# A decoder layer: VectorE clips and rounds the second step's context tile after the step's maxima have been copied to rows

**Profile.** How to read it: one execution, slowest core, us unless ns; L and a number is a source line. 1 busy time by engine, 2 the same in 40 slices (tenths; PEclk the granted TensorE clock), 3 DMA queues, 4 the chain that set the end, 5 groups by cost and what they waited for, 6 DMA issues and landing times.

```text
span 778.1 us, 11949 instructions
## 1 busy us (share of the span) xinstructions
PE 733.1 (94%) x3567; PEld 538.8 (69%) x3576; DVE 479.3 (62%) x852; ACT 428.4 (55%) x925; POOL 200.6 (26%) x149
## 2 busy tenths in 40 slices
PE   6979999999999999999999997889999977999996
PEld 5758668767767767766866842367767656788884
DVE  5957557556656656755755753456776777566554
ACT  5448668668668667767766885543434471212111
POOL 6160240230230330330420000033433374122111
PEclk9989999999999999999999986899999998999999
DMA  9646435435445444444443764273454121122101
GB/s 298 184 126 203 111 86 192 112 94 182 110 113 161 113 126 145 115 146 124 109 116 80 217 182 153 77 243 137 151 183 151 56 83 55 60 76 93 70 28 54
DMA packets 55553, 99.45 MB, mean 128 GB/s; under 512 B 11104, under 2 KB 22112, under 8 KB 54624
## 3 DMA queue, kind: packets, MB, share of 16 engines
q1 hardware_dynamic: 55232, 98.65, 41.5%
q10 hardware_dynamic: 288, 0.39, 0.2%
HBM read 56.54 MB, written 16.91 MB: 94 GB/s over the span
## 4 chain that ended last, share of the span: by engine, by line
PE 61%; issue 16%; DVE 8%; POOL 5%; DMA 4%; SPq 3%; ACT 2%; POOLq 0%; DVEq 0%; ACTq 0%
PE bank L457 36%; PE bank L518 8%; PE bank L544 8%; PE bank L558 6%; POOL xb L1093 2%; DVE st L1306 2%; SPq L233 1%; POOL mv L1043 1%; DMA ctx_scratch<-ctxs 1%; PE bank L476 1%; DMA xres<-in_x 1%; DMA w_raw<-in_wqkv 1%; DVE x1s L1404 1%; PE bank L672 1%; POOL xres L1038 1%
## 5 line engine op out<-in xcount | busy, mean ns | idle before, releaser
L800 ACT ACTIVATE probs<-bank 128x512 f32<-128x512 f32 x256 | 154.6, 605 | 126.3 <-PE bank L544 123.4
L1230 DVE TENSOR_REDUCE m_col<-bank 128x1 f32<-128x512 f32 x256 | 172.5, 686 | 78.4 <-PE bank L518 77.9
L805 ACT ACTIVATE bank<-bank,m_col 128x512 f32<-128x512 f32 x256 | 171.5, 670 | 19.3 <-DVE m_col L1230 18.6
L457 PE MATMUL bank<-big_hi,w_hi 128*128 128x512 f32 x384 | 157.6, 410 | 6.0 <-DVE big_lo L1123 6.0
L457 PE MATMUL bank<-big_lo,w_hi 128*128 128x512 f32 x384 | 153.5, 400 | 0.0
L457 PE MATMUL bank<-big_hi,w_lo 128*128 128x512 f32 x384 | 152.1, 396 | 0.0
L544 PE MATMUL bank<-qp,kp 98*128 98x512 f32 x256 | 108.2, 424 | 0.4 <-ACT probs L800 0.4
L518 PE MATMUL bank<-kp,qp 96*128 96x512 f32 x256 | 105.7, 413 | 2.1 <-ACT bank L805 2.1
L457 PEld LDWEIGHTS bank<-big_hi,w_hi 128*128 128x128 f32 x384 | 73.9, 192 | 24.6 <-DVE big_lo L1123 6.0
L1027 POOL TENSOR_SCALAR c_raw<-c_raw,sc 128x1024 f32<-128x1024 f32 x16 | 19.2, 1202 | 258.4 <-DMA c_raw<-in_ctx 252.3
L457 PEld LDWEIGHTS bank<-big_hi,w_lo 128*128 128x128 f32 x384 | 73.4, 191 | 17.2
(11 more groups left out here) (137 smaller groups left out, 1003.0 us busy)
## 6 DMA issues: line engine op xcount, KB each, us to landing
w_raw<-in_wqkv SPq DMA_DIRECT2D x7, 1536.0 KB, 7.6
c_raw<-in_ctx SPq DMA_DIRECT2D x16, 512.0 KB, 4.0
qp<-q_hi SPq DMA_DIRECT2D x128, 64.0 KB, 2.0
kp<-k_hi SPq DMA_DIRECT2D x124, 64.0 KB, 2.0
big_raw<-in_xT SPq DMA_DIRECT2D x16, 256.0 KB, 5.3
qp<-q_lo SPq DMA_DIRECT2D x64, 64.0 KB, 2.0
c_scratch<-c_q SPq DMA_DIRECT2D x16, 256.0 KB, 2.2
r_all<-r_scratch SPq DMA_DIRECT2D x64, 64.0 KB, 2.0
```

Source lines behind the costliest of these rows:

```text
L457: mm = nc.tensor.matmul(dst, lhs[a], rhs[b], start=(k == 0 and n == 0) if first is None else False, stop=(k == last_k and n == 2))
L800: nc.scalar.activation(probs[:, j, t, :], bank(ST0 + i % 2), ACT.Exp).then_inc(sem["exp_ok"], 1)
L805: nc.scalar.activation(bank(MAX[n % 3]), bank(MAX[n % 3]), ACT.Exp, bias=m_col[:, n:n + 1], accum_out=l_col[:, 1 - par, n:n + 1]).then_inc ...
L1230: nc.vector.reduce_max(m_col[:, n:n + 1], bank(MAX[n % 3]), AX, negate=True).then_inc(sem["rowmax"], 1)
```

**Timings so far.**

- time, median of 3 runs: 778.13 us (776.52 to 780.59)
- profiled execution: its own time, its span: 779.85 us, 778.1 us
- TensorE busy in the span: 733.1 us (94%)
- VectorE busy: 479.3 us (62%)
- ScalarE busy: 428.4 us (55%)
- GpSimd busy: 200.6 us (26%)
- mean granted TensorE clock: 0.97

**Reference program.**

```
x = layernorm(x + attention(x))                 # 32 heads of 32, x is 2 x 512 x 1024
x = layernorm(x + fake_quant(x) @ fake_quant(ctx_4096))
x = layernorm(x + base(x) + top-2 LoRA experts(x))

def attention(x):
    qkv = x @ wqkv + b
    probs = softmax(q @ k.T / sqrt(32))
    return (probs @ v) @ ow + ob

def fake_quant(x, s, z):
    q = clip(round(x / s + z), 0, 255)
    return (q - z) * s
```

**Patch.** In the second step, clip and round of that step's own tile leave their places among the maxima (behind the thirteenth and the fifteenth) and stand behind the two copies to m_row. The first step's tile, which the second step also clips and rounds, stays where it was, and the other steps are as before.

```diff
-                    if proj and n == (12 if second else 8) and not begin:
+                    if proj and n == 8 and not begin and not second:
                         clip_context(s)
...
-                    if proj and n == (14 if second else 13) and not begin:
+                    if proj and n == 13 and not begin and not second:
                         round_context(s)
...
                     nc.vector.tensor_tensor(m_row[:, 1, :], banks[rows_bank(s)][0:NS, 0:P], m_row[:, 0, :].bitcast(f32), ALU.subtract).then_inc(sem["m_ok"], 1)
+                if second:
+                    clip_context(s)
+                    round_context(s)
```

**After the run.** About level: a run takes 0.33% less time than it did.

The changed kernel took 775.83 us (median of 16 runs, 773.98 to 778.42), the kernel before 778.18 us on the same chips (16 runs, 775.94 to 781.3): a ratio of 0.9967 with a 95% interval of 0.9954 to 0.998, so 1.6 to 3.6 us less. Timed once more, unedited, it took 775.3 us against 778.94 (ratio 0.9959, 0.9942 to 0.9977).

The account below looks back on a forecast made before the run. VectorE's clip and round, waiting for GpSimd, bound the second step, then TensorE. The 4.1 us won gives 774.0; a clock fall costing 2 us gives 776.1. The likeliest time was put between them: 774.9 us, range 772.3 to 777.3.

Parts of the forecast that it names:

- The direction: Whole kernel: faster; chances 0.37 for faster by over 0.5%, 0.58 for within 0.5%, 0.05 for slower by over 0.5%.
- TensorE carries the win to the end: From the first shifted score on, the chain is TensorE up to the second stage, so 4.1 us should reach the end.
- the transposition would start at 46.1 us: Second step, TensorE: the last maximum ends near 45.5 us and the transposition of the maxima starts 5.5 us earlier.
- the queue would be busy with key copies until 48.56: Second step: the queue that issues the maxima's copy into qp has key copies until 48.56 us, so not all is kept.
- The new gap on TensorE: Behind nine products and one score, over by about 48.6 us, TensorE waits about 3 us for the first shifted score.
- clip and round would fit into the new gap: VectorE: some 3.1 us of added work, 47.3 to 50.4 us, lies inside TensorE's gap; the next maxima are not late.
- the first shifted score would come 3.26 us behind the issue of the copy of the maxima: Copy into qp to first shifted score: the lag from before (52.65 to 55.91 us) was taken over unchanged.
- the forecast's 51.8: First shifted score: by the same lag behind the copy's issue it comes at 51.8 us, 4.1 us earlier.
- the score would move from 55.91: First shifted score in the kernel before: 55.91 us, taken as the start from which 4.1 us are won.
- the clock might fall behind the new gap and cost 2 us: Third step, TensorE: some 4 us may run at half rate, losing 2 us and giving 776.1; undecided from the rows.
- The rival that the gain is the clock kept over the nine products: Nine products after TensorE's old gap took 4.20 us at 1.2 GHz; a later experiment's rival credits their clock with 1.8 us.

**Why the prediction was right, and in which steps it was off.**

The main cause: in the second step VectorE's clip waited for GpSimd's scaled tile with the last maxima queued behind it, so GpSimd, the clip and the rounding set when TensorE could transpose the maxima; the change takes all three off that path. The transposition, which all sixteen maxima have to precede, moved from 51.61 us (49.47 in a second trace) to 45.89 (45.76), and the first shifted score of the third step from 55.91 (52.99) to 50.81 (50.55). With the rounding alone moved the kernel took 777.16 us, against 778.94 before and 775.3 for the whole change on the same chip; with GpSimd's tile as late as in the first trace of before, the rounding gave 1.5 of the transposition's 5.7 us and the clip with its wait 4.2.

The direction, and that TensorE carries the win to the end: right. From the third step's transposition of maxima (78.1 us before, 73.1 after) to the last one (473.9 and 469.1) it took 395.8 and 396.0 us. The forecast of 774.9 us (772.3 to 777.3) holds the measured 775.83.

That the transposition would start at 46.1 us: right, 45.89. That the queue would be busy with key copies until 48.56: right, 48.26, and it is what bounds the score now. The new gap on TensorE, forecast at about 3 us, was 2.35 us. With the maxima's copy issued ahead of the second head's key copies the gap shrank from 2.35 to 0.90 us, and the kernel took 773.78 us against 775.3 for the change on the same chip.

That clip and round would fit into the new gap: right, though rounding took 2.73 us instead of 1.55. Both ended at 50.4 us, ahead of the first shifted score at 50.81, and TensorE waited for no maximum.

That the first shifted score would come 3.26 us behind the issue of the copy of the maxima, as in the trace of before: this term was mis-sized. Once TensorE is there first, the score follows the issue by 2.51 us (50.81 less 48.30; between 2.51 and 2.58 in the six traces where it waited for the copy). In the first trace of before the copy's second part took 2.5 us to land, where it took 1.8 to 2.0 us in those six, and the nine products at the 1.2 GHz level and the maxima product behind them (started at 55.63 us) lasted nearly as long. TensorE's weight load waited only 0.2 us for the copy, so the lag was no price of the copy in general. The first shifted score came 1 us earlier than the forecast's 51.8.

That the score would move from 55.91: here a number of one execution stood for all. When the kernel before is traced again, that score starts at 52.99. GpSimd scales the tile behind its share of the weight split, and that waits for a weight load which landed at 40.51 us in one trace and at 38.35 in the other; before the change this lateness went 1:1 to TensorE. So the win was 5.1 us against the slower execution, which at 779.85 us was also 1.7 us over the median, and 2.2 us against the faster one (52.99 to 50.81), which at 776.34 us was 2.5 us under the median of its twelve. The true landmark lies between: over all eight traces the tile was scaled at 46.1 us in the median, 0.6 us ahead of the slower execution and 1.6 us behind the faster. Behind the change the lateness is harmless: in a changed kernel with eight filler products and the tile delivered as late as 47.2 us the score still started at 51.10.

That the clock might fall behind the new gap and cost 2 us, which the rows could not tell: both happened. Behind a gap of 2.35 us the granted clock stayed at 1.00; in another execution of the same kernel, behind a gap of 2.21 us, it was 0.66 in the mean of 51 to 56 us, and the third step took 1.6 us longer. With eight filler products in the gap the kernel took 774.52 us against 775.3, which points the same way but is not separated from no difference. The mean granted clocks suggest that the fall is the usual case: 16 of 23 executions of the changed kernel have 0.972 or less, as the trace with the fall, and their median is 1.4 us over that of the other seven.

Together these give the size: 2.2 to 5.1 us won at the first shifted score, less 1.6 us in the executions where the clock falls. The two measured differences, 2.35 and 3.6 us, lie in this. An estimate from the figures above: 5.1 us, less 0.6 for the late tile of that trace, less 1.6 in some two of three executions, is 3.4 us. How often each case occurs was not traced. The predicted win of 3.2 us (778.13 to 774.9) was near partly by luck: a lag too long by 0.75 us stood against a start of 55.91 that lies some 0.6 us late, and a place halfway between a clock that falls and one that stays came near what a mixture of both gives.

The rival that the gain is the clock kept over the nine products explains 0.8 of the 5.1 us at most. From the transposition to the score it took 4.30 us in the first trace of before, with those nine at the 1.2 GHz level, and 3.52 us in the second (49.47 to 52.99), at 2.4 GHz without any filler; there the score waited for the copy of the maxima instead, and the change still brings it 2.2 us nearer. With twenty filler products in the old gap the kernel before ran the nine at 1.00 and took 779.41 us against 778.6 (ratio 1.0007, 0.9994 to 1.0019). That time alone says little, as the fillers ended 0.4 us behind the last maximum and held the transposition themselves.

**What to carry to other kernels.**

In an in-order queue, work that waits for another engine delays everything behind it: look at what the wait stands in front of, and put work that nothing needs soon behind the last result that the critical engine waits for. Behind such a move, follow the next link: here it was the order of DMA issues on SyncE's queue, worth some 1.5 us more by the medians. And before a difference is sized by one trace, hold the profiled execution's time against the median; where it is off by as much as the effect, a landmark in it may be too. A filler that is to keep the clock has to end before what it fills in for, in the fastest execution too, or its own length blurs the test.

**What the runs showed of the hardware.**

A gap of nearly the same length on TensorE lowers the clock in one execution and not in the next. In the second and third step the clock fell with gaps of 5.36 us (the kernel before), 3.75 (the rounding alone moved) and 2.21 us (the changed kernel), and stayed at 1.00 with gaps of 3.59 (the kernel before) and 2.35 us (the changed kernel). The Trainium skill (TensorE: Matmul & The Clock Gate, "What's actually happening") describes a gate that sets the clock by how busy the engine has recently been; the two levels 1.2 and 2.4 GHz that it names appear here as 0.50 and 1.00.

VectorE's rounding of a 128x1024 tile took 0.73 us with GpSimd quiet and 2.73 us in the changed kernel, where it started at 47.71 us while GpSimd ran a subtraction:

```profile
47.20 2.68 POOL L990 TENSOR_TENSOR w_lo<-w_raw,w_hi 128x1024 fp32r<-128x1024 f32 x1
49.85 1.48 POOL L988 TENSOR_SCALAR w_hi<-w_raw 128x1024 fp32r<-128x1024 f32 x1
```

The subtraction ended at 49.88 us and the rounding at 50.44, 0.56 us later, somewhat under the 0.73 us that it took with GpSimd quiet; GpSimd's next instruction took 1.48 us instead of 1.05. The Trainium skill (SBUF — State Buffer, "SBUF: two separate sides") says that VectorE, in a mode that uses two ports, and GpSimd take turns on a shared port pair, one blocking the other for a whole instruction. The trace agrees with such a block in both directions; which mode the rounding ran in, it does not show.
